# Feature 0's last addition issued by GpSimd, and one transpose for both tiles' edge attributes, in a graph network's edge loop

## What was changed

`feat0` leaves VectorE's list and enters GpSimd's, between the two record gathers of a step; GpSimd waits for `w4` and `u`, and `u` and `w4` are not written again before it is done. `outputs` of both tiles now stand side by side on VectorE. The record is laid out with the 32 attributes first and its buffer is widened to 64 floats a tile, the rest zeroed once, so that one transpose of 96 columns turns the attributes of both tiles (tile 1's begin at row 64). `wf1` has a copy for each tile with the other rows zero, and the attribute product in `hidden` becomes one product for each tile, of 96 rows and 128 columns, behind the receiver products. ScalarE copies 96x128 in place of 32x256.

```diff
...
 STEP = 256
 STEPS = (E - G) // STEP + G
 REC = 38
-A_ID, B_ID, SH, ATTR = 0, 1, 2, 6
-RECK = ATTR + 32
+A_ID, B_ID, SH, ATTR = 32, 33, 34, 0
 HID = 32
 ROW = 3 * MUL + 4 * MUL
 TILES_E = STEPS * STEP // 128
...
                 for c in range(2):
                     act.dma_start(ws1ab[:, c, 2 + q, :], w_s1[c]).then_inc(w_in, 16)
                 act.dma_start(keep["ws1c"][:, 2 + q, :], w_s1[2]).then_inc(w_in, 16)
-                act.dma_start(keep["wf1"][:, q, :], a["L0_gnn_W_f1"]).then_inc(w_in, 16)
+                for t in range(2):
+                    act.dma_start(keep["wf1"][2 * HID * t:2 * HID * t + HID, t, q, :], a["L0_gnn_W_f1"]).then_inc(w_in, 16)
                 act.dma_start(w2_raw[32 * q:32 * q + 32, :], a["wf2"]).then_inc(w4_in, 16)
                 act.dma_start(w2_raw[64 + 32 * q:96 + 32 * q, :], a["ws2"]).then_inc(w4_in, 16)
             act.wait_ge(var_done, 1)
...
         def sem(name):
             return ctx.enter_context(nc.semaphore(name))
 
-        rec = [sb(f"rec{k}", [128, 2, REC]) for k in range(R)]
+        rec = [sb(f"rec{k}", [128, 2, 2 * HID]) for k in range(R)]
         oh = [sb(f"oh{k}", [128, 2, NG]) for k in range(R)]
         rows = [sb(f"rows{k}", [128, 2, ROW]) for k in range(V)]
         q0s = [sb(f"q0s{k}", [NG, 2, MUL], F32R) for k in range(U)]
-        recT = [sb(f"recT{k}", [HID, 2, 128]) for k in range(U)]
+        recT = [sb(f"recT{k}", [3 * HID, 128]) for k in range(U)]
         ohT = [sb(f"ohT{k}", [NG, 2, 128], F32R) for k in range(U)]
         z = sb("z", [128, 2, 128], F32R)
         prod = sb("prod", [128, 2, 3 * MUL])
...
         off = sb("off", [128, 2, NG])
         is_lo = sb("is_lo", [128, 1])
         sign = sb("sign", [128, 1])
-        ps_tr = ps("ps_tr", [128, 4, 128])
+        ps_tr = ps("ps_tr", [128, 3, 128])
         ps_a = ps("ps_a", [128, 2, 4 * MUL])
         ps_hi = ps("ps_hi", [128, 4, 128])
         ps_f = ps("ps_f", [128, 4 * MUL])
...
         rec_landed = [sem(f"rec_landed{k}") for k in range(U)]
         rows_landed = [sem(f"rows_landed{k}") for k in range(V)]
         q0_landed = [sem(f"q0_landed{k}") for k in range(U)]
-        names = ("rows_set off_ready oh_ready tr_done recT_ready ohT_ready a_ready prod_ready pair_ready ip_ps "
+        names = ("pad_set rows_set off_ready oh_ready tr_done recT_ready ohT_ready a_ready prod_ready pair_ready ip_ps "
                  "ip_ready hid_done abs_ready exp_ready ln_ready ssp_ready zc_ready z_ready f_ps s_ps fs_ready w_ready term_ready dot1_ready dot2_ready "
                  "u_ready v3_ready v3_second w4_ready feat0_ready out1_done tile_summed acc_done")
         S = {n: sem(n) for n in names.split()}
...
 
         @block.gpsimd
         def _(pool):
-            def records(s):
+            for k in range(R):
+                pool.memset(rec[k][:, :, REC:2 * HID], 0.0).then_inc(S["pad_set"], 1)
+            pool.wait_ge(S["pad_set"], R)
+
+            def record(s, t):
                 wait(pool, S["out1_done"], 2 * (s - R + 1))
                 wait(pool, S["oh_ready"], s - R + 1)
-                for t in range(2):
-                    pool.indirect_dma_start(
-                        out=rec[s % R][:, t, :], out_offset=None, in_=a["rec"],
-                        in_offset=bass.IndirectOffsetOnAxis(ap=keep["ids"][:, 2 * s + t:2 * s + t + 1], axis=0)
-                    ).then_inc(rec_landed[s % U], 16)
+                pool.indirect_dma_start(
+                    out=rec[s % R][:, t, 0:REC], out_offset=None, in_=a["rec"],
+                    in_offset=bass.IndirectOffsetOnAxis(ap=keep["ids"][:, 2 * s + t:2 * s + t + 1], axis=0)
+                ).then_inc(rec_landed[s % U], 16)
+
+            def feat0(s):
+                pool.wait_ge(S["w4_ready"], s + 1)
+                pool.wait_ge(S["u_ready"], s + 1)
+                wait(pool, S["tile_summed"], 2 * s)
+                pool.tensor_tensor(feat[:, :, 0:MUL], u[:, :, 0, :], w4[:, :, :], ALU.add).then_inc(S["feat0_ready"], 1)
 
             def gather(s):
                 k = s % V
...
                 if exists(s + 5):
                     gather(s + 5)
                 if exists(s + 9):
-                    records(s + 9)
+                    record(s + 9, 0)
+                if exists(s):
+                    feat0(s)
+                if exists(s + 9):
+                    record(s + 9, 1)
             iterations(body)
 
         @block.vector
...
                     dve.wait_ge(S["s_ps"], n + 1)
                     if t == 0:
                         wait(dve, S["v3_ready"], s)
+                        wait(dve, S["w4_ready"], s)
                     dve.tensor_tensor(w[:, t, :], ps_s[:, t, :], fs[:, t, :], ALU.mult).then_inc(S["w_ready"], 1)
 
             def products(s):
...
             def scalars(s):
                 k = s % V
                 dve.wait_ge(S["w_ready"], 2 * s + 2)
+                wait(dve, S["feat0_ready"], s)
                 wv = w[:, :, :].rearrange("p t (a b u) -> p t a b u", a=2, b=2)[:, :, :, 0, :]
                 x0 = rows[k][:, :, 3 * MUL:4 * MUL].unsqueeze(2).to_broadcast([128, 2, 2, MUL])
                 dve.tensor_tensor(u[:, :, :, :], wv, x0, ALU.mult).then_inc(S["u_ready"], 1)
...
             def fourth(s):
                 dve.wait_ge(S["dot2_ready"], s + 1)
                 dve.tensor_tensor(w4[:, :, :], dot[:, 1, :, :], w[:, :, 3 * MUL:4 * MUL], ALU.mult).then_inc(S["w4_ready"], 1)
-
-            def feat0(s):
-                dve.wait_ge(S["w4_ready"], s + 1)
-                dve.tensor_tensor(feat[:, :, 0:MUL], u[:, :, 0, :], w4[:, :, :], ALU.add).then_inc(S["feat0_ready"], 1)
 
             def outputs(s, t):
                 c = s % R
...
                     second_vectors(s)
                     fourth(s)
                     outputs(s, 0)
-                    feat0(s)
                     outputs(s, 1)
             iterations(body)
 
...
                 k = s % U
                 act.wait_ge(S["tr_done"], s + 1)
                 wait(act, S["hid_done"], s - U + 1)
-                act.activation(ohT[k][:, :, :], ps_tr[0:NG, 2:4, :], ACT.Copy).then_inc(S["ohT_ready"], 1)
-                act.activation(recT[k][:, :, :], ps_tr[0:HID, 0:2, :], ACT.Copy).then_inc(S["recT_ready"], 1)
+                act.activation(ohT[k][:, :, :], ps_tr[0:NG, 1:3, :], ACT.Copy).then_inc(S["ohT_ready"], 1)
+                act.activation(recT[k][:, :], ps_tr[0:3 * HID, 0, :], ACT.Copy).then_inc(S["recT_ready"], 1)
 
             def onehots(s):
                 c = s % R
...
                 pe.wait_ge(S["oh_ready"], s + 1)
                 wait(pe, S["recT_ready"], s)
                 for t in range(2):
-                    pe.transpose(ps_tr[0:NG, 2 + t, :], oh[c][:, t, :], keep["ident"][:, :])
-                for t in range(2):
-                    ins = pe.transpose(ps_tr[0:HID, t, :], rec[c][:, t, ATTR:RECK], keep["ident"][:, :])
-                ins.then_inc(S["tr_done"], 1)
+                    pe.transpose(ps_tr[0:NG, 1 + t, :], oh[c][:, t, :], keep["ident"][:, :])
+                pe.transpose(ps_tr[0:3 * HID, 0, :], rec[c][:, :, :].rearrange("p t k -> p (t k)")[:, 0:3 * HID],
+                             keep["ident"][:, :]).then_inc(S["tr_done"], 1)
 
             def receivers(s, g):
                 k = s % U
...
                 pe.wait_ge(S["recT_ready"], s + 1)
                 pe.wait_ge(q0_landed[k], 16 * (s // U + 1))
                 pe.wait_ge(S["ip_ready"], s + 1)
-                pe.matmul(ps_hid, keep["wf1"][:, :, :].rearrange("p q k -> p (q k)"),
-                          recT[k][:, :, :].rearrange("p a b -> p (a b)"), start=True, stop=False)
                 for h in range(2):
                     pe.matmul(ps_hid, q0s[k][:, h, :], ohT[k][:, :, :].rearrange("p a b -> p (a b)"),
+                              start=(h == 0), stop=False)
+                for t in range(2):
+                    pe.matmul(ps_hi[:, t, :], keep["wf1"][:, t, :, :].rearrange("p q k -> p (q k)"), recT[k][:, :],
                               start=False, stop=False)
                 pe.matmul(ps_hid, keep["ws1c"][:, :, :].rearrange("p q k -> p (q k)"),
                           ipT[:, :, :].rearrange("p a b -> p (a b)"), start=False, stop=True).then_inc(S["hid_done"], 1)
...
             sb("ids", [128, TILES_E], I32)
             sb("step_group", [1, STEPS], I32)
             sb("tab", [NG, G, 2, 4 * MUL], F32R)
-            sb("wf1", [HID, 4, HID])
+            sb("wf1", [3 * HID, 2, 4, HID])
             sb("ws1c", [128, 4, HID])
             sb("w2", [128, 2, 4 * MUL], F32R)
             prepare(nc, a, keep, scratch)
...
     rec[1:, A_ID] = i["src"].astype(np.float32)
     rec[1:, B_ID] = i["dst"].astype(np.int32).view(np.float32)
     rec[1:, SH:SH + 4] = i["edge_attr_4"]
-    rec[1:, ATTR:RECK] = i["edge_attr_32"]
+    rec[1:, ATTR:ATTR + 32] = i["edge_attr_32"]
     i["rec"] = rec
 
     def by_path(w):
...
```

(6 more changed lines are left out.)

## The program it belongs to

```python
ip1 = jnp.einsum('eum,eum->eu', p1[edge_dst], p1[edge_src]) / 3.0
s0 = jnp.concatenate([pd0, pd0, ip1], axis=-1)
w = ssp(edge_attr @ W_f1) @ W_f2 * (ssp(s0 @ W_s1) @ W_s2)     # [E, 4*128], ssp = softplus - log 2
w1, w2, w3, w4 = jnp.split(w, 4, axis=-1)
x0e, x1e = split_irreps(x[edge_src])
sh0, sh1 = (edge_sh[:, 0], edge_sh[:, 1:4])
out0 = w1 * x0e * sh0[:, None] + w4 * (jnp.einsum('eum,em->eu', x1e, sh1) / jnp.sqrt(3.0))
out1 = w2[:, :, None] * x0e[:, :, None] * sh1[:, None, :] + w3[:, :, None] * x1e * sh0[:, None, None]
out = jax.ops.segment_sum(merge_irreps(out0, out1), edge_dst, num_segments=N)
```

## Where the time went without the edit

| what | before |
|---|---|
| time, median of 3 runs | 2387.73 us (2384.36 to 2388.17) |
| time of the profiled execution | 2388.09 us |
| its span | 2386.3 us |
| VectorE (DVE) busy over the span | 1961.6 us, 82% |
| TensorE (PE) busy over the span | 2072.2 us, 87% |
| ScalarE (ACT) busy over the span | 1610.9 us, 68% |
| GpSimd (POOL) busy over the span | 1144.2 us, 48% |
| `feat0`'s instruction, L691, on VectorE | 166 times |

### Its profile

One profiled execution on the slowest core, in us unless ns is written; L12 is line 12 of the kernel. 1 busy time (PEld: TensorE's weight loads), 2 busy tenths in 40 slices (PEclk: granted clock), 3 DMA queues, 4 the chain that ended last, 5 costly groups with the idle time before them and its releaser, 6 DMA issues. The chain is left out here.

```text
span 2386.3 us, 42554 instructions
## 1 busy us (share of the span) xinstructions
PE 2072.2 (87%) x11242; PEld 1428.5 (60%) x11242; DVE 1961.6 (82%) x4785; ACT 1610.9 (68%) x4390; POOL 1144.2 (48%) x898
## 2 busy tenths in 40 slices
PE   1777599999999999999999999978099999999991
PEld 1255355555555555555555555548099999999991
DVE  8977489999999999999999999964266666666663
ACT  1855488888888888888888888831155555556550
POOL 0000378888888888888888888810300000000004
PEclk9999799999999999999999999965599999999996
DMA  2011244444444444444444444421566566566534
GB/s 65 1 31 31 80 152 140 144 139 142 143 140 142 142 144 139 139 146 141 138 144 144 139 142 143 131 97 64 154 246 215 195 208 212 195 209 213 194 134 138
DMA packets 127526, 337.50 MB, mean 141 GB/s; under 512 B 23066, under 2 KB 71285, under 8 KB 127333
## 3 DMA queue, kind: packets, MB, share of 16 engines
q0 software_dynamic: 46144, 169.09, 23.3%
q1 hardware_dynamic: 72559, 151.68, 19.3%
q10 hardware_dynamic: 8630, 14.55, 1.8%
HBM read 283.99 MB, written 29.99 MB: 132 GB/s over the span
## 5 line engine op out<-in xcount | busy, mean ns | idle before, releaser
L591 POOL DMA_INDIRECT rows<-node_rows,rec x332 | 547.4, 1649 | 78.3 <-issue 73.4
L580 POOL DMA_INDIRECT rec<-in_rec,ids x332 | 372.1, 1121 | 366.2 <-issue 318.7
L1423 PE MATMUL ps_h<-xT,w 128*128 128x256 f32 x3264 | 413.4, 283 | 5.4 <-DVE w L1362 5.4
L1423 PEld LDWEIGHTS ps_h<-xT,w 128*128 128x128 f32 x3264 | 407.7, 191 | 16.6 <-issue 5.2
L1286 POOL DMA_INDIRECT acc<-y_slots,slot x20 | 25.0, 1249 | 638.5 <-ACTq L1204 632.7
L876 PE MATMUL ps_sum<-feat,oh 128*125 128x512 f32 x664 | 317.4, 601 | 7.8 <-DVE feat L691 7.8
L765 ACT ACTIVATE term<-rows,rec 128x128 f32<-128x128 f32 x996 | 323.7, 392 | 0.0
L702 DVE SCALAR_TENSOR_TENSOR feat<-u,rec,v 128x128 f32<-128x128 f32 x996 | 286.8, 339 | 0.0
L864 PE MATMUL ps_f<-w,z 64*128 64x512 f32 x664 | 244.0, 447 | 2.0 <-issue 1.9
L867 PE MATMUL ps_s<-w,z 64*128 64x512 f32 x664 | 243.7, 446 | 0.0
L1327 ACT ACTIVATE gate<-ps_h,raw 128x256 f32<-128x256 f32 x136 | 64.4, 474 | 250.4 <-PE ps_h L1423 250.4
(11 more groups left out here) (238 smaller groups left out, 4573.4 us busy)
## 6 DMA issues: line engine op xcount, KB each, us to landing
raw<-in_wc SPq DMA_DIRECT2D x136, 769.0 KB, 4.2
q0s<-tab SPq DMA_DIRECT2D x166, 125.0 KB
x_slots<-zero_slots SPq DMA_DIRECT2D x17, 512.0 KB, 5.7
xs_tile<-x_slots SPq DMA_DIRECT2D x17, 512.0 KB
y_slots<-y ACTq DMA_DIRECT2D x17, 512.0 KB, 3.2
rec<-in_rec,ids POOLq DMA_INDIRECT x332
rows<-node_rows,rec POOLq DMA_INDIRECT x332
node_rows<-brow ACTq DMA_DIRECT2D x10, 437.5 KB
```

What stands on the lines that cost most here:

```text
L580: pool.indirect_dma_start(out=rec[s % R][:, t, :], out_offset=None, in_=a["rec"], in_offset=bass.IndirectOffsetOnAxis(ap=keep["ids"][:, 2 ...
L591: pool.indirect_dma_start(out=rows[k][:, t, :], out_offset=None, in_=scratch["rows"], in_offset=bass.IndirectOffsetOnAxis(ap=rec[s % R][:, ...
L1423: ins = pe.matmul(ps_h[f % 4][:, h, :], w1[f % 4][:, i, at:at + 128], xT[k][:, x, c, :], start=(c == 0 and i == x), stop=(c == 3 and i == LO))
```

## Forecast, written ahead of the run

VectorE was taken as the bound: removing feat0 saves 0.34 us a step, less 0.13 for the late sums, over 145 steps 30 us, so 2387.7 - 30 = 2358 us, range 2330 to 2450.

## Measured

The edit cost 8.0% of the run time.

The changed kernel takes 2576.93 us (median of 4 runs, 2575.34 to 2580.65) against 2387.95 us before on the same chip: a ratio of 1.0797, 95% interval 1.0779 to 1.0816. It is 189 us slower; the profiled execution took 2575.34 us.

What follows compares the result with a forecast made beforehand.

Steps and rivals of the forecast that it cites:

- the late result: TensorE's sums wait for feat0 behind a record gather, up to 1.5 us later; VectorE's total waits: 0.13 us a step.
- what bounds the loop: From 700 to 1400 us VectorE is busy throughout, 7.69 us a step; removing feat0 saves 0.34 us.
- 145 of the 166 steps: Loop steps counted as bound by VectorE; at 0.34 us each the saving is 49 us at most.
- the transpose and the second product: On TensorE and ScalarE: a little saved by transpose and copy, given back to TensorE by the second product; counted as nothing.
- the length of the addition on GpSimd: In GpSimd's list: feat0's 256 elements a partition take some 0.7 us, judged by the vector operation's 1.02 for 384.
- whether GpSimd had room: GpSimd's fastest step of 6.39 us becomes 7.1 with feat0, under the new 7.35; gather stretching taken as partly elastic.
- The other side: GpSimd already fills its step, gathers not elastic: feat0 adds about 0.4 us a step, 58 us, 2446 us; slower: 0.38.

Runs made afterwards that it cites:

- the transpose part alone: The changed kernel with feat0 put back on VectorE between the two outputs; wide record buffers, single transpose and two attribute products stay: 2384.75 us, ratio 0.999.

## Afterwards

### Why the prediction was wrong

The prediction was 2358 us with a range of 2330 to 2450; the kernel took 2576.93 us. The direction was wrong, and the time lies outside the range.

**The main cause.** GpSimd's addition costs VectorE time in two ways: it holds up VectorE instructions that read two operands from SBUF, and its result comes late. The same addition issued by GpSimd into a spare tile, with feat0 still on VectorE and nobody using the spare, took the kernel from 2384.75 (the transpose part alone) to 2540.85 us: 0.94 us a step for an addition that VectorE does in 0.34. With feat0 also taken off VectorE, and still nobody waiting, the kernel took 2460.57 us, 76 us more than with the transpose part alone; this is the price of moving the arithmetic. The larger part of the 189 us is the late result: the changed kernel, whose sums wait for the addition, took 2576.93 us, 116 us more again. There VectorE waits 1.09 us a step for the sums, while its outputs are stretched by 0.41 us a step, where the kernel without the wait had 0.77 us of stretching; 1.09 - 0.36 = 0.73 us a step is 121 us in 166 steps. With VectorE's total put three microseconds later the waits went, the stretching grew to about 1.04 us a step, and the kernel took 2510.7 us.

**Right: what bounds the loop.** The prediction took VectorE as the bound, with 0.34 us of feat0 in a list without gaps. In the changed kernel VectorE's busy time a step less the stretching is 7.79 - 0.41 = 7.38 us, 0.31 less than the 7.69 before. It counted only 145 of the 166 steps as bound; the changes a step measured here, times 166, give the kernels' times (0.93 x 166 = 154 for the 156 us of the spare addition), so nearly all are.

**Right: the transpose and the second product count for nothing.** With them alone the kernel took 2384.75 us, ratio 0.999 (0.9977 to 1.0002), though TensorE worked 29 us less in 700. (The second product was to give back to TensorE what the transpose saved; it did not, and that had no effect.)

**Right: the length of the addition on GpSimd.** Some 0.7 us was estimated from the vector operation; it took 745 ns.

**Wrong: the term that was left out.** The sum charged the addition to GpSimd alone and asked only whether GpSimd had room. It had: in 700 us of the changed kernel it stood 46.6 us waiting for `w` and 14.0 us for `w4`. The missing term is what the addition does to VectorE, 0.94 us a step measured beside feat0 and 0.77 without it, more than twice the 0.34 saved. GpSimd's vector operation of 1.02 us had done little harm where it stood, beside VectorE's `w` and `prod`, which take one operand from PSUM, while the new addition met the outputs, which take both from SBUF. The changed kernel has both cases: in the 40 steps of 79 in which the addition fell on the outputs they were longer every time, and in the 39 in which it fell on `w` and `prod` nothing was. The Trainium skill (SBUF — State Buffer, section "SBUF: two separate sides") calls the shared pair of ports an exclusive lock and not a bandwidth split: whoever starts first keeps it for the whole instruction. By that rule the addition had to be put beside an instruction that reads PSUM. The trace agrees in kind: a memset of 749 ns in the addition's place, which reads nothing, left the outputs at 338 ns and `z` (a VectorE instruction with both operands in SBUF) at 471 ns, where the addition had made them 415 and 953. It agrees in size too: `z` always ends 0.29 us after the addition does, so a hit costs more the later the addition ends against the instruction's own end: the outputs lost 0.53 us where the addition began 0.10 us before the one it held up, and 0.94 where it began some 0.3 us after. The trace does not agree on who wins: by the records `z` began first, at 1013.85 against 1014.25, and was held up all the same.

**Wrong in size: the late result.** The prediction saw that the sums would wait behind a record gather, up to 1.5 us later, and took off 0.13 us a step. In the changed kernel the total waits 1.09 us a step, 86.4 us in 79 steps, all of it in every second step, in which the sums start 3.72 us behind the first output instruction where it had been 1.53, so 2.19 us later. The gather of 3.10 us in front of the addition was there before the change; three smaller things were not seen. The record gather behind it took 1.66 us, where the kernel with feat0 still on VectorE has 1.07; the addition's own 0.73 us follows; and VectorE, without feat0, comes to its total 0.34 us sooner. And TensorE, now idle for 2.19 us before these sums, ran part of the time at the lower of its two clock levels: where the granted clock was 0.55 four sums took 3.41 us in place of 1.88. Of the 1.09 us the lower clock is 0.23; the other 0.86 stand at the full clock. A memset of one column at the addition's place, for which the sums wait, with feat0 on VectorE, took the kernel to 2418.01 us: 33 us more than with the transpose part alone, or 0.20 us a step, which is near what the prediction had allowed. So it is not the place in the list alone that made the result dear.

**The other side as it was named.** The prediction's way to a slower kernel was a full GpSimd, at 2446 us. With a memset of 749 ns, which holds up nobody, added to GpSimd's list and feat0 left on VectorE, the kernel took 2456.54 us, so a longer list is a real cost. Some three quarters of it came because the delay pushed GpSimd's vector operation under VectorE's `dot` (an addition with both operands in SBUF), which then took 733 ns on average in place of 420.

**Open.** That a lock on ports is what holds VectorE up is the reading that fits; the runs show which instructions are held and until when, not the ports. Why the record gather grew from 1.07 to 1.66 us was not tested. That VectorE holds up the stretched gathers (0.95 to 3.10 us) is inferred from where they end, at the end of the first outputs (1010.49 + 3.10 = 1013.59 against 1012.69 + 0.86, by the length of three undisturbed outputs), and not shown by a run of its own; some gathers of 0.95 us ran beside the same instructions. A kernel in which every addition stands beside VectorE's PSUM instructions wasn't tried.

### What to carry to other kernels

Before an operation is moved from VectorE to GpSimd, look at what VectorE does while it would run: a GpSimd operation that reads SBUF cost nothing here beside VectorE instructions that take an operand from PSUM, and beside those with both operands in SBUF it can cost VectorE more than the move saves (here 0.94 us against 0.34). Busy time in a profile can hide this, for a blocked instruction counts as busy, so compare the mean length of the same instruction between kernels. And a result that TensorE's list awaits should not stand behind gathers of varying length.

### What the runs showed of the hardware

- A GpSimd addition of 0.74 us with its operands in SBUF lengthened VectorE's three outputs from 0.86 to 1.80 us or z from 0.47 to 1.42 us; a GpSimd multiplication of 1.02 us beside dot lengthened it from 0.40 to 1.41 us. A memset of 749 ns lengthened nothing that it ran beside.
- A VectorE instruction that was held up ended a fixed time after GpSimd's operation: 0.29 us for z (all 41 hits in 700 us of the spare addition) and for dot (all 27 with the memset), whether its record had begun 0.1 or 0.4 us before GpSimd's.
- With the base at 7.7 us a step, the spare addition cost 0.94 us in every step, 156 us in 166 steps, with hardly any spread (2539.94 to 2541.47 us): two steps of different shape, the outputs struck in one and z in the next, lose the same.
- After 2.19 us idle TensorE took 3.41 us for four sums where its granted clock was 0.55, and 1.95 us in a step where the clock stayed up; before the change they took 1.88 us.
